# Local attention of a six-layer block: scores and outputs of two slots at a time, with other products between them

### What does this kernel compute?

```python
def attn_layer(x, Wqkv, qs, ksc, Wo):
    b, n, _ = x.shape
    q, k, v = jnp.split(x @ Wqkv, 3, -1)
    sh = lambda t: t.reshape(b, n, HEADS, DIM_HEAD).transpose(0, 2, 1, 3)
    q, k, v = (sh(q), sh(k), sh(v))
    q, k = l2norm(q) * qs, l2norm(k) * ksc
    # rotary tables with a scale: q * cos + rotate_half(q) * sin, the same for k
    ...
    out = local_attention(q, k, v)   # softmax(8 q k^T, masked to lags 0..32) v, blocks of 32 x 64
    return out.transpose(0, 2, 1, 3).reshape(b, n, INNER) @ Wo

for i in range(6):
    x = attn_layer(shift_tokens(x), Wqkv[i], q_scale[i], k_scale[i], Wo[i]) + x
    x = ffn_layer(shift_tokens(x), ln_g[i], ln_b[i], W1[i], b1[i], W2[i], b2[i]) + x
```

### What was edited?

The lags become: scores 7, exponentials 8, reciprocal 9, transposed probabilities 10, outputs 11, projection 12. Scores of two units are written together in every odd slot, and the outputs of two units later in the same slot, with the value product and the feed-forward step between them; the two projections are at the end of the even slot. The mask product covers both units. The two query blocks (tokens 0 to 31 and 32 to 63) that look at the same 64 keys become one product with 64 queries, so a unit has 12 score products where it had 16. VectorE takes the maxima of two units in one instruction, and ScalarE copies the outputs of two units in one instruction. Keys, values, spread values and probabilities get more buffers; the order within a slot is rewritten on every engine.

```diff
-L_QKV, L_ROPE, L_COS, L_SUM, L_TURN, L_SCORE, L_V, L_MOVE, L_EXP, L_PROB, L_PROJ = 1, 2, 3, 4, 5, 6, 5, 6, 7, 8, 9
+L_QKV, L_ROPE, L_COS, L_SUM, L_TURN, L_V, L_EXP, L_REC, L_PROB, L_PROJ = 1, 2, 3, 4, 5, 6, 8, 9, 10, 11
+L_SCORE, L_ATTEND, L_OUT = 7, 11, 12
 FFN_FIRST, FFN_EVERY = TICKS // NCH + L_PROJ, TICKS // NCH
...
-BLOCKS = ((0, 0), (0, WINDOW), (WINDOW, 2 * WINDOW), (2 * WINDOW, 3 * WINDOW))
+BLOCKS = (((WINDOW, BAND, BAND + WINDOW), (BAND, BAND + WINDOW, P)), ((0, 0, BAND),))
...
-        sl_ps, ol_ps = scores[:, :, 0:P], scores[:, :, P:2 * P]
+        sl_ps = scores[:, :, 0:2 * P].rearrange("p r (i k) -> p r i k", i=2)
+        ol_ps = scores[:, :, 2 * P:4 * P].rearrange("p c (i n) -> p c i n", i=2)
...
+        qkT_local = qkT + [e_spare[:, 13 * F:14 * F]]
+        vt_local = [v[:, :] for v in vt] + [e_spare[:, 14 * F + i * GV:14 * F + (i + 1) * GV] for i in range(2)]
+        pr_local = [pr[i % 2][:, i // 2 * GB:(i // 2 + 1) * GB] for i in range(4)]
...
+        def pair_at(u, lag):
+
+            return (u - lag, u - lag + 1) if (u - lag) % 2 == 0 and live(u - lag) else None
+
+        def through(t):
+
+            return TICKS + min(max(t, 0), LOCAL)
...
-            def score(t, u):
-                pe.wait_ge(a.qkT_moved, TICKS + t + 1)
-                pe.wait_ge(a.exp_ready, TICKS + t)
-                if live(u - 1 - L_PROB):
-                    pe.wait_ge(a.oT_moved, TICKS + u - L_PROB)
-                st = qkT[t % 2]
+            def score(pair_, u):
+                pe.wait_ge(a.qkT_moved, TICKS + pair_[1] + 1)
                 for r in range(2):
-                    pe.matmul(sl_ps[:, r, :].rearrange("p (a k) -> p a k", a=2), ident16[:, :],
-                              over(local_mask[:, :], [P, 2, BAND], 1), start=True, stop=False, skip_group_check=True)
-                for pair in range(2):
-                    for key, lo in BLOCKS:
+                    pe.matmul(sl_ps[:, r, :, :].rearrange("p i (a k) -> p (i a) k", a=2), ident16[:, :],
+                              over(local_mask[:, :], [P, 4, BAND], 1), start=True, stop=False, skip_group_check=True)
+                for blocks in BLOCKS:
+                    for t in pair_:
+                        st = qkT_local[t % 3]
+                        for pair in range(2):
+                            for key, lo, hi in blocks:
+                                for r in range(2):
+                                    row = slice(r * HD, (r + 1) * HD)
+                                    mm = pe.matmul(sl_ps[lo:hi, r, t % 2, pair * BAND:(pair + 1) * BAND],
+                                                   st[row, pair * P + lo:pair * P + hi],
+                                                   st[row, (2 + pair) * P + key:(2 + pair) * P + key + BAND],
+                                                   start=False, stop=True, skip_group_check=True)
+                mm.then_inc(a.sc_ready, 2)
+
+            def attend(pair_):
+                pe.wait_ge(a.pT_moved, TICKS + pair_[1] + 1)
+                for t in pair_:
+                    pe.wait_ge(a.v_spread[t % 2], 64 * (t // 2 + 1))
+                    for k, (_, lo, hi) in enumerate(SPANS):
                         for r in range(2):
...
-                mm.then_inc(a.sc_ready, 1)
-
-            def attend(t, u):
-                pe.wait_ge(a.pT_moved, TICKS + t + 1)
-                pe.wait_ge(a.v_spread[t % 2], 64 * (t // 2 + 1))
-                pe.wait_ge(a.oT_moved, TICKS + t)
-                if live(u - L_EXP):
-                    pe.wait_ge(a.exp_ready, TICKS + u - L_EXP + 1)
-                for k, (_, lo, hi) in enumerate(SPANS):
-                    for r in range(2):
-                        for pair in range(2):
...
+                            for pair in range(2):
+                                row = slice(pair * HD, (pair + 1) * HD)
+                                at = SLOT_V[k][pair] * P + r * HD
+                                values = vt_local[t % 6] if k == 2 * pair else vx[t % 4]
+                                mm = pe.matmul(ol_ps[r * HD:(r + 1) * HD, pair, t % 2, lo:hi], values[row, at:at + HD],
+                                               pT[t % 2][row, r * P + lo:r * P + hi],
+                                               start=True, stop=True, skip_group_check=True)
+                mm.then_inc(a.o_ready, 2)
+
+            def clear(u):
+                if pair_at(u, L_SCORE) or pair_at(u, L_ATTEND):
+                    pe.wait_ge(a.exp_ready, through(u - L_SCORE))
+                    pe.wait_ge(a.oT_moved, through(u - L_ATTEND))
...
-            def slot(u):
...
+            def feed_forward(u):
                 c, step = ffn_step(u)
                 if c is not None:
                     ffn(c, step)
                 c = ffn_last(u)
                 if c is not None:
                     down(c, 2)
+
+            def slot(u):
+                if live(u - L_PROB):
+                    turn_probs(u - L_PROB, u)
+                if live(u - L_QKV):
+                    queries(u - L_QKV)
+                if live(u - L_TURN):
+                    turn_queries(u - L_TURN)
+                clear(u)
+                if pair_at(u, L_SCORE):
+                    score(pair_at(u, L_SCORE), u)
                 if live(u - L_V):
                     values(u - L_V)
-                if live(u - L_SCORE):
-                    score(u - L_SCORE, u)
-                if live(u - L_PROB):
-                    attend(u - L_PROB, u)
-                for t in projections(u, 2):
+                feed_forward(u)
+                if pair_at(u, L_ATTEND):
+                    attend(pair_at(u, L_ATTEND))
+                for t in pair_at(u, L_OUT) or ():
                     project(t)
...
-            def maximum(t, u):
-                if live(t):
-                    dve.wait_ge(a.sc_ready, TICKS + t + 1)
-                    if live(u - L_PROB):
-                        dve.wait_ge(a.o_ready, TICKS + u - L_PROB + 1)
-                    dve.wait_ge(a.exp_ready, TICKS + t - 1)
-                    dve.tensor_reduce(negmax[t % 2][:, :].rearrange("p (r a) -> p r a", r=2),
-                                      sl_ps.rearrange("p r (a k) -> p r a k", a=2), AX.X, ALU.max, negate=True)\
-                        .then_inc(a.negmax_ready, 1)
+            def maximum(u):
+                scored = pair_at(u, L_SCORE)
+                if scored:
+                    dve.wait_ge(a.sc_ready, TICKS + scored[1] + 1)
+                    dve.wait_ge(a.oT_moved, through(u - L_ATTEND + 2))
+                    dve.wait_ge(a.exp_ready, TICKS + scored[0])
+                    dve.tensor_reduce(negmax_pair[:, :].rearrange("p (r i a) -> p r (i a)", r=2, i=2),
+                                      sl_ps.rearrange("p r i (a k) -> p r (i a) k", a=2), AX.X, ALU.max, negate=True)\
+                        .then_inc(a.negmax_ready, 2)
...
+            def even_slot(u):
+                cosines(u - L_COS)
+                if bursts(u - 1):
+                    pT_copy(u - L_PROB)
+                inverse(u - L_REC)
+                turned(u - L_SUM)
+                feed_forward(u)
+                maximum(u - 1)
+                summed(u - L_QKV)
+                normed(u - L_ROPE)
+                add(u - L_PROJ)
+                if bursts(u - 1):
+                    qkT_copy(u - L_TURN)
+
+            def odd_slot(u):
+                feed_forward(u)
                 if bursts(u):
                     pT_copy(u - L_PROB)
...
+                cosines(u - L_COS)
+                inverse(u - L_REC)
+                if bursts(u):
+                    qkT_copy(u - L_TURN)
                 turned(u - L_SUM)
-                cosines(u - L_COS)
-                if bursts(u - 1):
-                    normed(u - L_ROPE)
-                    inverse(u - L_EXP)
+                normed(u - L_ROPE)
+                if bursts(u):
+                    v_copy(u - L_V)
+                summed(u - L_QKV)
...
+            def outputs(u):
+                attended = pair_at(u, L_OUT)
+                if attended:
+                    b, g = attended[0] // GROUPS, attended[0] % GROUPS
+                    act.wait_ge(a.o_ready, TICKS + attended[1] + 1)
+                    if g == 0:
+                        act.wait_ge(a.y_ready, B + max(attended[0] - GROUPS, 0))
+                    act.copy(oT[b % 2][:, g * GV:(g + 2) * GV].rearrange("p (i c n) -> p i c n", i=2, c=2),
+                             ol_ps.rearrange("p c i n -> p i c n")).then_inc(a.oT_moved, 2)
...
+            def even_slot(u):
+                outputs(u)
+                pT_copy(u)
+                squares(u)
+                feed_forward(u)
+                qkT_copy(u)
+                exponentials(u, range(GH // 2))
+                v_copy(u)
+                exponentials(u, range(GH // 2, GH))
+
+            def odd_slot(u):
+                exponentials(u, range(GH))
+                if (u + 1) % GROUPS == 0:
```

(163 more changed lines are left out.)

38 lines of the change are left out of this document (5 added, 33 removed).

### What did one profiled run look like?

The page is one execution under the profiler, slowest core; times in us unless marked ns, Lnnn a source line. Parts: engine busy times, 40 slices in busy tenths (PEclk is TensorE's granted clock), DMA queues, the critical chain, the costliest instruction groups (busy, mean ns, idle before and its releaser), DMA issues.

```text
span 2529.7 us, 98074 instructions
## 1 busy us (share of the span) xinstructions
PE 2407.3 (95%) x36438; PEld 1706.8 (67%) x36442; DVE 1996.9 (79%) x4388; ACT 1882.2 (74%) x6630; POOL 1765.3 (70%) x1605
## 2 busy tenths in 40 slices
PE   7999888879999999999999999999999999899999
PEld 6888555546666666666666666666667666477874
DVE  5555699978888888888888888888888888655644
ACT  4777799868888888888888888888888888533323
POOL 2888887488888888888888888888888888222200
PEclk9999999989999999999999999999999999899999
DMA  4001210021112111211112111211111111100000
GB/s 123 15 15 16 51 14 13 10 85 36 33 34 66 38 36 33 58 42 42 34 41 59 42 33 34 64 39 38 33 54 47 41 33 34 33 1 1 1 1 17
DMA packets 177876, 91.06 MB, mean 36 GB/s; under 512 B 40974, under 2 KB 174328, under 8 KB 177408
## 3 DMA queue, kind: packets, MB, share of 16 engines
q1 hardware_dynamic: 168574, 80.42, 11.8%
q0 software_dynamic: 8192, 4.21, 1.4%
q10 hardware_dynamic: 642, 0.15, 0.0%
HBM read 30.57 MB, written 3.76 MB: 14 GB/s over the span
## 4 chain that ended last, share of the span: by engine, by line
PE 82%; DVE 9%; issue 5%; POOL 2%; ACT 1%; SPq 0%; DMA 0%; DVEq 0%; POOLq 0%; ACTq 0%
PE bank L1197 13%; PE bank L1214 9%; PE scores L1249 7%; PE bank L1260 7%; PE bank L1204 6%; PE scores L1231 6%; PE bank L1186 3%; PE bank L1292 3%; PE bank L1301 2%; PE bank L1310 2%; PE bank L639 2%; PE scores L1225 2%; DVE rg_prod L1011 2%; PE scores L671 2%; PE bank L1934 1%
## 5 line engine op out<-in xcount | busy, mean ns | idle before, releaser
L1636 POOL TENSOR_TENSOR rs<-ssc,neg_half 128x8 f32<-128x8 f32 x384 | 643.5, 1676 | 39.0 <-DVE ssc L1456 39.0
L1564 ACT ACTIVATE pr<-scores,negmax 128x64 f32<-128x64 f32 x1536 | 460.2, 311 | 50.1 <-DVE negmax L1464 25.0
L1626 POOL TENSOR_TENSOR t_pair<-qn_pair,tabs 128x512 f32<-128x512 f32 x384 | 488.8, 1273 | 12.3 <-DVE qn_pair L1444 11.7
L1616 POOL TENSOR_TENSOR pr<-pr,rec 128x256 f32<-128x256 f32 x384 | 235.1, 612 | 283.5 <-DVE rec L1436 283.5
L1197 PE MATMUL bank<-wqk,xs 128*128 128x512 f32 x768 | 403.6, 608 | 11.4 <-DVE qn_pair L1444 10.3
L1564 ACT ACTIVATION_READ_ACCUMULATOR pr<-scores,negmax 128x1 f32 x1536 | 311.3, 203 | 0.0
L1083 POOL DMA_INDIRECT rg_win<-rg_images,share_down x256 | 256.4, 1001 | 71.2 <-issue 54.9
L1452 DVE TENSOR_REDUCE ss<-sq 128x8 f32<-128x512 f32 x384 | 261.6, 681 | 33.3 <-ACT sq L1587 32.4
L1444 DVE TENSOR_TENSOR qn_pair<-bank,rs 128x512 f32<-128x512 f32 x384 | 258.1, 672 | 27.1 <-POOL rs L1636 26.9
L1555 ACT COPY vt<-bank 128x256 f32<-128x256 f32 x361 | 135.1, 374 | 188.0 <-issue 187.6
L1417 DVE TENSOR_TENSOR qr_pair<-t_pair 128x512 f32<-128x512 f32 x384 | 266.3, 694 | 0.3 <-issue 0.2
(11 more groups left out here) (313 smaller groups left out, 5500.4 us busy)
## 6 DMA issues: line engine op xcount, KB each, us to landing
rg_prod<-vt SPq DMA_DIRECT2D x1536, 32.0 KB, 1.9
wqk<-in_L_ffn_Wqkv SPq DMA_DIRECT2D x20, 256.0 KB, 2.9
rg_win<-rg_images,share_down POOLq DMA_INDIRECT x256
wv<-in_L_ffn_Wqkv SPq DMA_DIRECT2D x20, 128.0 KB, 2.3
wo<-in_L_ffn_Wo SPq DMA_DIRECT2D x20, 128.0 KB
w<-in_L_ffn_W SPq DMA_DIRECT2D x6, 341.0 KB
rg_images<-rg_prod SPq DMA_DIRECT2D x1, 1625.0 KB, 8.6
ZT<-in_x SPq DMA_DIRECT2D x4, 256.0 KB, 4.1
```

The costliest lines, as they stand in the source:

```text
L1564: ex = act.activation(pr[t % 2][:, h * BAND:(h + 1) * BAND], sl_ps[:, h // 2, h % 2 * BAND:(h % 2 + 1) * BAND], ACT.Exp, bias=negmax[t % 2 ...
L1626: pool.tensor_tensor(t2[t % 2][:, :].rearrange("p (i h f e) -> p i h f e", i=2, h=GH, f=2), qn[t % 2][:, :].rearrange("p (i h f e) -> p i ...
L1636: pool.tensor_tensor(rs[t % 2][:, :], ssc[t % 2][:, :], neg_half[:, 0:8], ALU.pow)\
```

### How long did it take before?

| | before |
|---|---|
| median of 3 runs | 2530.26 us (2529.76 to 2532.2) |
| the profiled execution, its time | 2531.49 us |
| the profiled execution, its span | 2529.7 us |
| TensorE matmuls, busy | 2407.3 us, 95% |
| VectorE, busy | 1996.9 us, 79% |
| ScalarE, busy | 1882.2 us, 74% |
| GpSimd, busy | 1765.3 us, 70% |
| chain that ended last | 82% TensorE, 9% VectorE, 5% issue |

### What did the forecast say?

TensorE was taken to bound the local layers (busy 294.0 of 300 us). Saving 0.29 us per two units, times 192, gave 56 us, less 15 us for waits and drain, about 41 us gained: 2490 us, between 2455 and 2535.

### What happened to the run time?

Change in run time: +2.6%.

The changed kernel takes 2595.55 us (2593.45 to 2599.56, 8 runs), the kernel before took 2530.76 us (2529.62 to 2533.33, 8 runs) beside it. The ratio is 1.0257, with a 95% interval of 1.0246 to 1.0268. The change costs about 65 us, where a gain was forecast.

The account below looks back on a forecast made before the run.

Parts of the forecast that it names:

- the saving in the scores: TensorE's score products: 32 recorded matmuls per unit become 24 at 12 ns each, saving 0.19 us per two units.
- The step on boundaries: Between full-size and small products on TensorE: six changes per two units become four, 0.05 us each, saving 0.10 us.
- The step on waits: In slots without a feed-forward step, the value copy may hold TensorE 0.1 to 0.2 us; 10 us allowed.
- The step on the drain: At the kernel's end, the drain becomes two slots longer and costs 5 us.
- The strongest way to the other side: ScalarE and VectorE's new order makes TensorE wait 0.4 us more per pair than saved: about 2565 us; slower had chance 0.20.

### Why was the prediction wrong?

**The main cause.** The kernel became slower because the score products became slower. Two units' scores took 0.78 us of TensorE before and take 1.19 us now, 0.41 us more in each of 192 pairs of slots, 79 us. With four narrow products per unit put back in the old order, and all else of the change kept, the kernel took 2540.9 us in place of 2595.6, so 55 of the 65 us went.

**The step that failed** was the saving in the scores: a unit's 32 recorded matmuls become 24, and each was taken to keep its 12 ns. It forecast 0.19 us less per pair, and 0.41 us more came. The 12 ns was no price of an instruction. It was the mean distance between the starts of small products that ran side by side, all of one shape, in eight parts of the array (one of them lasts 0.22 us on average). The change broke both conditions:

- Shape. A product of 64 queries uses 64 columns of the array, one of 32 queries 32 columns, and going from one shape to the other costs 0.14 to 0.21 us. The changed kernel groups its products and has one such change inside the stretch. With the same 48 matmuls in turn, and so 7 changes, a pair's scores took 2.03 us in place of 1.19 (2736 us in all), 0.14 us for each further change; in the kernel before, merging the wide product alone, with 3 changes per unit, took its scores from 0.39 to 1.01 us (2750 us in all), 0.21 us for each if the wide product itself costs nothing. With the wide product split in two, the shape uniform and the order of the columns kept, the scores fell from 1.19 to 0.93 us and the kernel from 2596 to 2557 us. Of these 0.26 us the one change is 0.14 to 0.21; the rest is not separated. On TensorE's modes, the Trainium skill, TensorEngine Tiling (Array Packing), section Key Properties, says that changing the tiling mode, and not just the tile, drains the engine. These traces agree, with 0.14 to 0.21 us for each change.
- Order. The grouping that limits the changes puts all products for tokens 64 to 127 first and all for 0 to 63 last, so at each time half of the array's columns has nothing. Nor does the merged product relieve the part that it uses: 32 narrow matmuls on four parts of the array took 0.58 us and 16 wide ones on two parts 0.61 us, eight one after the other in each part in both cases. With narrow products, going back to one block after the other took the scores from 0.93 to 0.78 us and the kernel from 2557 to 2541 us. The two remedies exclude each other as long as one product is wide.

**The step on boundaries** said that six changes between full-size and small products become four and save 0.10 us per pair, at 0.05 us each. Right in direction and too small: everything but the scores became 0.22 us shorter per pair, 42 us in all (mask 0.09 us, outputs 0.13, projections 0.21 less, the value product 0.11 more). That boundaries are the reason is argued from where the time went; no run separates it. The count had priced the change from scores to outputs, which are both small products of two shapes, but not the new one inside the scores, where the two shapes meet; that is where the forecast lost its sign.

**The step on waits** allowed 10 us and named the value copy behind the exponentials. The waits grew by 0.82 us in 16 slots, 20 us in all, and the largest, 1.25 of the 1.77 us, was for another engine, GpSimd's scaling of the probabilities. With the scores as fast as before, the waits were 1.6 us above those of the kernel before in 16 slots and took up what TensorE's shorter stream had gained; so the reordering alone was no gain either (2540.9 us against 2531.5 us for the kernel before, measured beside it). With three quarters of that scaling left out, this kernel with the narrow scores fell to 2514.3 us, while the kernel before fell only from 2531.5 to 2527.3 us. The reordering made GpSimd's queue a second limit. ScalarE has its share: a part of the wait then moved to its copy of the values.

**The step on the drain**, two slots more, was put at 5 us, and from the last query product to the last projection it took 7 us more, 39.6 in place of 32.6. With two single waits of 2.8 and 2.7 us for ScalarE and the shorter first slots, all that lies outside the steady slots comes to 7 us.

**The strongest way to the other side**, eight exponentials on ScalarE behind one pair of scores, had the right sign and a time of 2565 us, for a reason that did not come about in the steady slots: there ScalarE idles 1.39 us before the outputs' copy, waiting for TensorE. Its sum does not fit its words either: 0.4 us more per pair than the change saves is 77 us, and 2612 us with the drain; 2565 us follows if 0.4 us is the whole wait, 0.11 us above the saving of 0.29.

Added up, the forecast was 56 us saved less 15 us. Measured were 79 us lost in the scores, 42 us saved elsewhere on TensorE, 20 us of waits and 7 us outside the steady slots: 64 us lost.

### What carries over to other kernels?

Where small products run side by side in parts of TensorE's array, do not price them by their number: here 48 took longer than 64. Ask how many the fullest part has to do one after the other, and how often the shape of the parts changes. Merging two of four into a wider one lost time here in every order tried (2596, 2736 and 2750 us), as the others stayed narrow; one shape in a burst, with the blocks of columns in turn, was the fastest. And when the fullest engine's stream is shortened by reordering all engines, look at what the second fullest does at its longest slot: with the narrow scores TensorE's own stream was 1.6 us shorter in 16 slots than before, and none of it arrived until GpSimd had less to do.

### What did the runs show of the hardware that was not expected?

The change of shape inside a burst of small products: 0.14 to 0.21 us, as long as 12 to 17 of the matmuls between which it stands, at 12 ns from start to start.

GpSimd's instructions became longer by their place alone. Groups of GpSimd from 1400 to 1700 us (busy us, mean ns, then idle before), before and after:

```profile
L1636 POOL TENSOR_TENSOR rs<-ssc,neg_half 128x8 f32<-128x8 f32 x70 | 116.4, 1662 | 2.9 <-DVE ssc L1456 2.9
L1616 POOL TENSOR_TENSOR pr<-pr,rec 128x256 f32<-128x256 f32 x69 | 42.2, 612 | 51.4 <-DVE rec L1436 51.4
```

```profile
L1695 POOL TENSOR_TENSOR rs<-ssc,neg_half 128x8 f32<-128x8 f32 x67 | 125.3, 1870 | 23.9 <-DVE ssc L1464 23.8
L1674 POOL TENSOR_TENSOR pr<-pr,rec 128x256 f32<-128x256 f32 x67 | 50.2, 750 | 15.4 <-DVE rec L1444 15.4
```

The same scaling takes 612 ns before and 750 ns after, the power 1662 and 1870 ns, together 0.69 us more in a pair of slots. The timelines of VectorE and of GpSimd in the changed kernel show when:

```profile
1505.98 0.67 DVE L1425 TENSOR_TENSOR qr_pair<-t_pair 128x512 f32<-128x512 f32 x1
...
1508.05 0.85 DVE L1436 TENSOR_TENSOR t_pair<-qn_pair,tabc 128x512 f32<-128x512 f32 x1
...
1508.91 0.66 DVE L1425 TENSOR_TENSOR qr_pair<-t_pair 128x512 f32<-128x512 f32 x1
```

```profile
1506.15 0.97 POOL L1674 TENSOR_TENSOR pr<-pr,rec 128x256 f32<-128x256 f32 x1 [1.03 <-DVE rec L1444]
...
1507.08 1.27 POOL L1684 TENSOR_TENSOR t_pair<-qn_pair,tabs 128x512 f32<-128x512 f32 x1
1508.31 2.08 POOL L1695 TENSOR_TENSOR rs<-ssc,neg_half 128x8 f32<-128x8 f32 x1
```

The scaling at 1506.15 starts inside VectorE's instruction of 1505.98 and takes 0.97 us in place of 0.61. The power at 1508.31 starts inside VectorE's instruction of 1508.05 and takes 2.08 us in place of 1.64. It goes the other way round too: VectorE's instruction at 1508.05 starts inside GpSimd's of 1507.08 and takes 0.85 us in place of 0.69. These VectorE instructions read both operands from SBUF. Beside one that reads an operand from PSUM, the power is as short as alone:

```profile
1503.37 0.69 DVE L1452 TENSOR_TENSOR qn_pair<-bank,rs 128x512 f32<-128x512 f32 x1
...
1503.48 1.64 POOL L1695 TENSOR_TENSOR rs<-ssc,neg_half 128x8 f32<-128x8 f32 x1 [0.49 <-DVE ssc L1464]
```

The split is all but complete from 1300 to 1700 us. In the changed kernel 48 of 89 powers start inside a VectorE instruction with two SBUF operands (L1425 or L1436) and take 1.95 to 2.09 us, and 40 of the other 41 take at most 1.64 us; of 89 scalings 34 start more than 0.15 us before such an instruction ends and take 0.97 us, and the others take 0.60 to 0.62 us. In the kernel before only 6 of 93 powers, which take 2.08 to 2.10 us, and none of the 92 scalings start so.

The Trainium skill, SBUF — State Buffer, section Who interferes with whom, says that VectorE and GpSimd share a pair of ports as an exclusive lock, and that a VectorE instruction with two SBUF inputs contends with GpSimd's reads. These rows agree with a wait until the other ends, each 0.14 to 0.15 us shorter than what the other's record has left: 0.36 of 0.50 us, 0.44 of 0.59 us, 0.16 of 0.30 us. But VectorE's instruction at 1508.91 starts inside the power and takes its usual 0.66 us, so the power does not hold VectorE back over its whole length. No run here moved these instructions apart on purpose, so that the longer GpSimd instructions come from this overlap rests on the timelines of two orders, and that they are what made GpSimd late for TensorE is argued, not shown.
